# A fused transformer kernel whose TensorE begins with the first tokens' transposes instead of dummy products

### What does this kernel compute?

```python
x = x + attn_a(layernorm(x))   # causal, 16 heads of 64; q, k, v by einsum; softmax; w_o
x = x + ffn(layernorm(x))      # 16 gated experts, top 2 by softmax, and one shared expert
x = x + attn_b(layernorm(x))   # X + P: softmax over all keys, gelu on the heads, Wpost
x = x + ffn(layernorm(x))      # the same experts again
# x: (16, 256, 128); softmax(q k^T / 8) v per head
```

### What does the change do?

Both `fill` steps are taken out of PE's order: the 31 transposes at the start and the 6 between `qk:3` and `qk:0`. PE's first instructions are then those of `x_t:0`, two transposes of the first sequence's normalised tokens. Everything behind keeps its order and its banks; the other engines' orders are untouched. The function `fill` stays defined and isn't called. (The other lines of the table were only wrapped anew.)

```diff
 ORDER = {
     "pe": """
-        fill:31 x_t:0=0 qk:1=1 qk:3=2 fill:6 qk:0=3 qk:2=4 scores:0=5,6 scores:1=7,1 scores:2=3,0 scores:3=4,5 v:1=2
-        v:2=6 qk:4=1 qk:5=4 v:3=5 qk:7=2 v:0=6 x_t:1=7 turn:0=0 qk:6=4 turn:3=3 turn:2=0 scores:5=7,1 scores:4=5,4
...
+        x_t:0=0 qk:1=1 qk:3=2 qk:0=3 qk:2=4 scores:0=5,6 scores:1=7,1 scores:2=3,0 scores:3=4,5 v:1=2 v:2=6 qk:4=1
+        qk:5=4 v:3=5 qk:7=2 v:0=6 x_t:1=7 turn:0=0 qk:6=4 turn:3=3 turn:2=0 scores:5=7,1 scores:4=5,4 turn:1=0 v:6=1
...
```

More of the change, by code:

```diff
@@ L42 @@
     "pe": """
-        fill:31 x_t:0=0 qk:1=1 qk:3=2 fill:6 qk:0=3 qk:2=4 scores:0=5,6 scores:1=7,1 scores:2=3,0 scores:3=4,5 v:1=2
-        v:2=6 qk:4=1 qk:5=4 v:3=5 qk:7=2 v:0=6 x_t:1=7 turn:0=0 qk:6=4 turn:3=3 turn:2=0 scores:5=7,1 scores:4=5,4
-        turn:1=0 v:6=1 qk:9=6 turn:5=5 qk:8=4 qk:10=0 turn:4=3 turn:7=7 turn:6=2 av:0=1 scores:6=4,7 scores:7=2,3
-        scores:8=5,1 scores:9=7,6 turn:8=3 turn:11=2 qk:12=0 turn:10=3 av:2=4 av:1=6 av:3=7 turn:13=4 turn:9=5
-        qk:11=2 out:0=6 out:3 out:1 turn:12=5 v:5=7 turn:15=3 out:2 turn:14=0 scores:11=4,1 scores:12=5,2
@@ L48 @@
[L48 to L72, removed]
@@ L73 @@
-        down:34 down:35""",
+        x_t:0=0 qk:1=1 qk:3=2 qk:0=3 qk:2=4 scores:0=5,6 scores:1=7,1 scores:2=3,0 scores:3=4,5 v:1=2 v:2=6 qk:4=1
+        qk:5=4 v:3=5 qk:7=2 v:0=6 x_t:1=7 turn:0=0 qk:6=4 turn:3=3 turn:2=0 scores:5=7,1 scores:4=5,4 turn:1=0 v:6=1
+        qk:9=6 turn:5=5 qk:8=4 qk:10=0 turn:4=3 turn:7=7 turn:6=2 av:0=1 scores:6=4,7 scores:7=2,3 scores:8=5,1
+        scores:9=7,6 turn:8=3 turn:11=2 qk:12=0 turn:10=3 av:2=4 av:1=6 av:3=7 turn:13=4 turn:9=5 qk:11=2 out:0=6
+        out:3 out:1 turn:12=5 v:5=7 turn:15=3 out:2 turn:14=0 scores:11=4,1 scores:12=5,2 scores:10=0,7 av:5=4 av:6=3
@@ new lines @@
+        av:7=1 av:4=7 turn:18=3 out:5 turn:16=4 turn:17=0 out:6 out:7 turn:19=7 out:4 turn:22=1 qk:15=5 qk:13=2 v:7=6
+        turn:23=7 qk:14=5 v:4=3 x_t:2=1 turn:20=6 scores:15=2,0 scores:13=7,4 scores:14=1,5 turn:21=3 logits:0=0
+        gate_up:1=6 gate_up:2=2 av:9=5 av:11=7 av:10=4 av:8=0 turn:25=1 gate_up:4=3 gate_up:3=5 turn:24=6 gate_up:5=1
+        gate_up:0=7 gate_up:6=0 gate_up:7=4 turn:27=6 turn:30=7 out:10=5 out:8 turn:26=2 turn:28=1 out:11 out:9
+        turn:29=7 turn:31=2 cw_t:0=6 av:12=3 av:15=2 av:13=6 av:14=7 out:12 spread:5=4 spread:3=3 spread:4=1 out:13
@@ new lines @@
+        out:15 out:14 spread:8=0 gate_up:8=6 spread:2=7 spread:6=2 spread:7=3 down:0=1 down:4 down:5 spread:1=4
+        down:3 down:2 down:1 x_t:3=5 down:6 down:7 down:8 gate_up:9=7 logits:1=2 gate_up:11=4 gate_up:10=3
+        gate_up:14=6 gate_up:13=0 gate_up:15=5 x_t:4=1 gate_up:12=2 gate_up:17=7 cw_t:1=3 gate_up:16=4 spread:10=0
+        qk:17=1 spread:11=3 spread:15=5 spread:13=2 qk:16=0 spread:12=6 qk:18=5 v:8=3 scores:17=2,1 scores:16=7,0
+        scores:18=3,5 qk:20=4 spread:17=1 qk:19=6 down:10=0 down:11 spread:16=1 down:15 down:13 spread:14=7 down:17
@@ new lines @@
+        scores:19=6,4 scores:20=2,7 turn:32=1 qk:21=5 down:14 down:9 down:16 down:12 turn:34=3 turn:35=6 turn:33=2
+        qk:23=1 v:11=0 qk:22=4 turn:37=5 x_t:5=7 v:10=6 scores:21=0,3 scores:22=4,2 turn:36=6 v:9=5 qk:25=7 qk:26=3
+        turn:38=0 qk:24=5 v:15=1 turn:39=4 scores:23=0,6 scores:24=5,2 av:17=7 av:18=3 av:16=7 turn:43=4 turn:41=0
+        qk:27=7 turn:45=3 v:12=1 turn:40=0 turn:44=3 scores:26=6,7 scores:25=0,2 scores:27=4,5 av:20=1 av:19=3
+        turn:42=7 turn:47=6 qk:29=1 qk:28=2 turn:46=7 qk:30=0 v:14=6 v:13=5 turn:50=7 av:23=4 av:21=3 av:22=2
@@ new lines @@
+        scores:28=1,0 scores:29=5,4 turn:54=3 turn:51=2 turn:48=6 out:21=7 qk:31=3 out:16 out:19 turn:49=6 turn:55=1
+        out:23 out:18 out:17 out:22 turn:53=4 out:20 turn:52=6 scores:31=3,5 scores:30=2,0 av:25=1 av:26=4 av:24=7
+        av:27=6 x_t:6=2 turn:57=0 turn:59=4 turn:58=3 turn:60=6 logits:2=2 gate_up:19=5 gate_up:23=4 turn:61=0
+        gate_up:18=2 turn:63=6 turn:62=3 turn:56=0 gate_up:20=7 av:30=1 av:29=6 av:31=0 av:28=3 cw_t:2=5 gate_up:21=2
+        out:24=0 out:30 out:25 out:31 out:27 spread:21=1 spread:19=3 spread:20=5 spread:23=6 out:28 out:26
@@ new lines @@
+        spread:22=7 out:29 gate_up:24=2 gate_up:22=5 gate_up:26=1 gate_up:25=3 down:21=4 spread:26=0 x_t:7=5 down:18
+        spread:25=2 spread:24=6 down:19 logits:3=5 gate_up:27=6 gate_up:28=1 gate_up:30=7 down:20 gate_up:29=3
+        down:24 down:22 gate_up:32=5 gate_up:31=2 cw_t:3=0 down:25 gate_up:33=1 down:26 spread:29=6 spread:31=3
+        down:23 spread:30=7 spread:28=0 spread:33=2 down:27=1 gate_up:35=7 down:30 spread:35=0 gate_up:34=4
+        spread:32=6 spread:34=5 down:31 down:33 down:29 down:32 down:28 down:34 down:35""",
```

### What did one profiled run look like?

How to read it: one execution, slowest core, us unless ns; L and a number is a source line. 1 busy time by engine, 2 the same in 40 slices (tenths; PEclk the granted TensorE clock), 3 DMA queues, 4 the chain that set the end, 5 groups by cost and what they waited for, 6 DMA issues and landing times.

```text
span 192.3 us, 5006 instructions; the slowest of 8 cores (190.9 to 192.3 us)
## 1 busy us (share of the span) xinstructions
PE 185.2 (96%) x1637; PEld 164.7 (86%) x1637; DVE 151.5 (79%) x536; ACT 132.5 (69%) x424; POOL 81.2 (42%) x122
## 2 busy tenths in 40 slices
PE   6879999999999999999999999999999999999994
PEld 6668897897967987999999988788699697999994
DVE  0269978889999785789999898897499889478681
ACT  3469999999987944024799867799986672853320
POOL 5103776687970862100028165827912780010000
PEclk9999999999999999999999999999999999999999
DMA  6995083000000000000000000000000000000010
GB/s 120 232 407 211 7 176 151 3 2 2 3 2 3 0 3 2 0 3 0 0 3 2 2 3 0 3 0 3 0 2 3 2 0 3 0 0 3 2 31 27
DMA packets 2185, 6.82 MB, mean 35 GB/s; under 512 B 368, under 2 KB 880, under 8 KB 1904
## 3 DMA queue, kind: packets, MB, share of 16 engines
q1 hardware_dynamic: 1728, 5.71, 9.5%
q10 hardware_dynamic: 432, 0.79, 1.7%
HBM read 6.23 MB, written 0.26 MB: 34 GB/s over the span
## 4 chain that ended last, share of the span: by engine, by line
PE 74%; issue 9%; DVE 6%; DMA 5%; ACT 2%; POOL 2%; ACTq 0%; POOLq 0%; DVEq 0%
PE bank L667 13%; PE bank L706 12%; PE bank L679 11%; PE bank L693 10%; PE bank L598 9%; PE bank L600 8%; PE bank L599 8%; DMA raw_w<-in_attn_a 5%; PE bank L758 2%; POOL probs L468 2%; ACT probs L540 1%; DVE probs_t L872 1%; DVE negmax L850 1%; PE bank L620 1%; DVE xn L829 1%
## 5 line engine op out<-in xcount | busy, mean ns | idle before, releaser
L468 POOL TENSOR_TENSOR probs<-probs,rec 128x512 f32<-128x512 f32 x32 | 32.5, 1042 | 31.1 <-DVE rec L865 31.0
L473 POOL TENSOR_TENSOR probs<-probs,rec 128x128 f32<-128x128 f32 x64 | 33.4, 553 | 26.8 <-DVE rec L865 26.6
L872 DVE COPY probs_t<-bank 128x384 f32<-128x384 f32 (+1 forms) x64 | 38.2, 614 | 5.3 <-PE bank L679 5.2
L540 ACT ACTIVATE probs<-bank,negmax 128x256 f32<-128x256 f32 x64 | 29.8, 487 | 5.9 <-DVE negmax L850 5.0
L679 PE MATMUL bank<-ident,probs 128*128 128x128 f32 x224 | 32.2, 276 | 0.5 <-DVE probs_t L872 0.5
L540 ACT ACTIVATE probs<-probs,negmax 128x128 f32<-128x128 f32 x64 | 28.4, 453 | 1.4 <-DVE negmax L858 1.4
L679 PEld LDWEIGHTS bank<-ident,probs 128*128 128x128 f32 x224 | 25.2, 141 | 4.5 <-issue 1.7
L693 PE MATMUL bank<-probs_t,values 128*64 128x256 f32 (+1 forms) x256 | 26.6, 357 | 0.1
L580 ACT ACTIVATE silu_s<-bank 128x256 f32<-128x256 f32 x31 | 11.4, 384 | 20.1 <-DVE raw_e L961 11.3
L693 PEld LDWEIGHTS bank<-probs_t,values 128*64 128x64 f32 x256 | 16.8, 137 | 8.2 <-issue 1.2
L850 DVE TENSOR_REDUCE negmax<-bank 128x2 f32<-128x512 f32 x32 | 20.8, 679 | 2.5 <-PE bank L667 2.5
(11 more groups left out here) (109 smaller groups left out, 443.8 us busy)
## 6 DMA issues: line engine op xcount, KB each, us to landing
raw_e<-in_experts SPq DMA_DIRECT2D x1, 1728.0 KB, 10.0
raw_w<-in_attn_b SPq DMA_DIRECT2D x1, 1536.0 KB, 8.2
raw_w<-in_attn_a ACTq DMA_DIRECT2D x3, 256.0 KB, 7.3
raw_w<-in_attn_a SPq DMA_DIRECT2D x3, 256.0 KB, 9.1
raw_o<-in_attn_a SPq DMA_DIRECT2D x1, 512.0 KB, 10.3
raw_o<-in_attn_b SPq DMA_DIRECT2D x1, 512.0 KB, 11.8
x<-in_x SPq DMA_DIRECT2D x2, 128.0 KB, 6.7
out_x<-x SPq DMA_DIRECT2D x2, 128.0 KB, 1.7
```

Source lines behind the costliest of these rows:

```text
L468: last = eng.tensor_tensor(probs[:, h % PROBS, :, :], probs[:, h % PROBS, :, :], rec[:, h % PROBS, :].unsqueeze(2).to_broadcast([P, TILES, ...
L473: last = eng.tensor_tensor(part, part, rec[:, h % PROBS, t:t + 1].to_broadcast([P, (t + 1) * P]), ALU.mult)
L540: last = eng.activation(probs[:, h % PROBS, t, 0:keys], scored, ACT.Exp, scale=-1.0 if causal else 1.0, bias=negmax[:, h % PROBS, t:t + 1] ...
L872: eng.tensor_copy(probs_t[:, h % TURNS, 0:cols], bank_of("turn", h)[:, 0:cols]).then_inc(turn_taken, 1)
```

### What were the times without the change?

| what | value |
|---|---|
| measured, median of 2 | 195.36 us (193.76 and 196.96) |
| the profiled execution's own time | 194.09 us |
| span of its slowest core, core 2 | 192.3 us |
| span of core 0 | 191.1 us |
| span of core 4, the shortest | 190.9 us |
| PE busy in core 2 | 185.2 us, 96% of the span |
| DVE, ACT, POOL busy | 151.5, 132.5, 81.2 us |
| PE's share of the chain that ended last | 74% |
| mean granted TensorE clock, all cores | 0.998 to 1.000 |

### What happened to the run time?

The edit cost 0.55% of the run time.

The kernel with the change took 196.38 us (median of 43 runs), the kernel before 195.73 us (median of 42, measured anew beside it). Their ratio is 1.0055, with a 95% interval of 1.0028 to 1.0081: slower by 0.55%, or about 1.1 us (0.0055 x 195.7). The verdict at 2% is "same". The slow executions of either kernel, over 1.5% above its fastest or with a die at a lower clock, are left out of the ratio, and the profiled one of after is one of them (197.7 us, since the tokens reached cores 2 and 7 late), so it is read core by core here.

What follows compares the result with a forecast made beforehand. The start was taken as bound by a chain through PE: transposes, products, scores. +1.6 - 0.65 gave about +0.95 us on cores like core 0, perhaps 0.2 on core 2; slowest core +0.2 to 0.9, so 195.8 us, range 193.9 to 197.6.

Steps and rivals of the forecast that it cites:

- A shift of the first scores reaches the end nearly whole: Scores on PE: core 2's began at 13.13 us against core 0's 12.05, and core 2 ended 1.2 us later.
- The real work pays the toll of the slow start, 1.6 us: PE from 6.84 us: without dummies, real work pays the about 1.6 us the 31 dummies lost to a slow beginning.
- Core 2, whose scores waited for a weight piece until 13.13 us, would lose only 0.2 us: Core 2's scores: delayed to 13.0 us, products would still be under the weight piece's 13.13; loss perhaps 0.2 us.
- The 31 dummies give no direct saving, since they end before the tokens are ready: PE's start: dummies end at 6.65 us, transposes waited for normalised tokens until 6.84, so removal saves nothing directly.
- The 6 dummies between the products cost 0.65 us: Between the query and key products, where PE is the limit: taking the 6 out saves 0.65 us.
- The granted clock reads 1.00, so the slow start is no throttle: PE's first microseconds: clock column reads 1.00 throughout, so the 1.6 us loss is the engine's start, not a throttle.
- The way to the other side: Launch start: slowness belongs to the launch, not PE's idleness; only the 0.65 us gain remains, 194.7 us; no separate chance.
- The tail on the slow side: Past the scores: PE's short waits keep it slow, costing several microseconds; slower by over 2% was given 0.07.

### Why was the prediction right, and where its steps were wrong?

The main cause: without the 31 dummy products PE meets its first real work cold and does the two transposes and the first of the four query and key products at about half pace. On core 0 the products and what stood between them took 5.89 us up to the first scores instead of 4.30. With only the 31 taken out the kernel was already 0.94% slower (interval 0.46 to 1.43%), and with four dummies left in their place it was as slow as with none (0.55% for both). Everything behind the first scores takes 179.0 to 179.5 us at the full clock, whatever happened ahead of it, so the loss stands in the total: 0.55%, about 1.1 us.

The forecast of 195.8 us, a small loss of 0.2 to 0.9 us from the 195.36 then known, had the sign right and the main mechanism, real work that pays for a slow beginning. The 196.38 us measured lies in its range (193.9 to 197.6), but that range also held no change at all, and the loss of 1.1 us is above the 0.2 to 0.9. Two of its errors pulled against each other (a toll sized too small, and dummies that already cost time on some cores), so that the small total is in part luck. Step by step:

- **A shift of the first scores reaches the end nearly whole.** This held, and more exactly than said. In the eight traces taken here, 54 of 64 cores end 179.0 to 179.5 us after their first scores; the other ten had a granted clock of 0.81 for most of the rest and took 199.1 to 199.4.
- **The real work pays the toll of the slow start, 1.6 us.** The mechanism held. The term was sized too small: core 0 lost 2.2 us in the products (5.89 against 3.65 at full pace) and 0.3 in the transposes. It also isn't one number: the products took 5.0 to 6.7 us to the scores on seven cores of the trace after (the eighth also waited 1.16 us for a weight piece). Before, the 31 dummies had taken 4.99 us on core 4 and 6.55 on core 1. The 1.6 was worked out from core 2 alone.
- **Core 2, whose scores waited for a weight piece until 13.13 us, would lose only 0.2 us.** This step failed. With four dummies at the start, which left the products as slow as with none, core 2 got its tokens in time (its transposes began at 6.61 us), its scores began at 14.01 without waiting for anything but the products, and it ended at 193.3 us instead of 192.3. The late piece hides no more than 0.99 us of a loss, and the slow pace took more. In the two traces of the change itself core 2 got its tokens late, so they don't show it.
- **The 31 dummies give no direct saving, since they end before the tokens are ready.** This step failed. It was true on core 2 (a wait of 0.18 us), but where the dummies ran slow for longer they ended late and held the transposes up. On cores 0, 1, 3 and 7 the transposes began straight behind the last dummy. Core 1, PE and DVE, first before, then after:

```profile
1.53 6.55 PE L595 MATMUL bank<-ident 128*128 128x128 f32 x31 [1.53 <-POOL minus_half L437]
6.29 0.60 DVE L829 TENSOR_SCALAR xn<-x,moments,root 128x128 f32<-128x128 f32 x2 [0.82 <-POOL root L456]
7.91 0.38 PE L620 MATMUL bank<-ident,xn 128*128 128x128 f32 x2
```

```profile
5.79 0.60 DVE L828 TENSOR_SCALAR xn<-x,moments,root 128x128 f32<-128x128 f32 x2 [0.82 <-POOL root L455]
6.54 0.66 PE L619 MATMUL bank<-ident,xn 128*128 128x128 f32 x2 [6.54 <-DVE xn L828]
```

  DVE began its normalising pass at 6.29 us and the transposes began at 7.91, 1.62 later, where without dummies the gap is 0.75. So 0.9 us were lost there, and by the same reckoning 1.5 us on core 3. Both ended near the slowest core of the kernel before (192.1 us, of 192.3). That fits a toll of 2 us or more on single cores and a measured loss of 1.1, though no run here takes the two effects apart.
- **The 6 dummies between the products cost 0.65 us.** Their own time was right, and where PE starts cold taking them out seems to save about that: the ratio is 1.0055 without them and 1.0094 with them, though the intervals overlap. As a saving to be had anywhere it is wrong: with the 31 kept and the 6 gone the kernel took 213.3 us, 9% more.
- **The granted clock reads 1.00, so the slow start is no throttle.** This reading was wrong. On a core whose tokens came late, after 1.92 us of idling behind its dummies, the column fell to 0.50 and four products started in a microsecond; the change's first products ran at the same four with the column at 1.00. So the pace is that of the 1.2 GHz level, and at the beginning the column can't be taken at its word. The Trainium skill, in "TensorE: Matmul & The Clock Gate", Part 1, says that the throttled state is the default and activity releases it; the paces and the 0.50 here agree.
- **The way to the other side, that the slow start belongs to the launch and not to PE.** It did not happen: in a second trace of the change a core whose first transposes began at 10.22 us still took 5.28 us over the products, where the full pace takes 3.65.
- **The tail on the slow side, that PE's short waits keep it slow past the scores.** It did not happen either: on core 0 seven rows of products started in the last 0.90 us before the scores, the full pace, and what follows took its usual 179.1 us.

### What carries over to other kernels?

Where a kernel is one chain through PE from the start, dummy products that keep PE busy until its data arrive can pay for themselves: here taking out the 31 alone made the kernel 0.94% slower (0.46 to 1.43%), 0.9 to 2.8 us of 195. Count their cost on every core, since they ended late on four of eight. Judge the clock at the start by the pace of like instructions, not by the clock column alone, and measure a pause between dense products before taking it for waste.

### What did the runs show of the hardware that was not expected?

- Sixteen rows of float32 products (128x128 against 128x256) back to back at full pace, followed by the scores, brought pairs of cores to a granted clock of 0.81 from about 12 us to past 160: 14 of 14 runs with the 31 or 37 dummies ahead and none between took 212.8 to 214.2 us. The kernel before, with 0.65 us of transposes of the identity between them, was that long in one of the 26 runs beside them. With the products at the slow pace it was rare too: of the 10 runs with the 31 taken out none was that long, and of the 10 with four dummies one (215.3 us). In the comparison of the change with the kernel before such executions, of 218 to 223 us, came up with both: 3 of 43 and 6 of 42. These took longer than the 14, with mean core clocks down to 0.82 in those of the change against 0.86 in the 14, and no trace of one was kept, so whether it is the same event isn't shown. So a low clock can come without the missing pause; the missing pause brought it every time. The 14 runs are all from one chip, within minutes.
- Small waits went with the full clock. In three traces of kernels without that pause, the five pairs of cores in which neither core waited between its first product and its scores were those at 0.81, and the seven in which at least one core waited 0.18 us or longer, or ran at the slow pace, kept the clock. That is a pattern in twelve pairs and not a test.
- The Trainium skill, in "TensorE: Matmul & The Clock Gate", Part 1, tells of a peak-current limiter that takes a whole die to 13/16 of the clock. The 0.81 here agrees with 13/16. The extent doesn't: in one run cores 0 and 1 had a mean clock of 0.858 and cores 2 and 3 of the same die 1.00 and 0.99, so here it went by pairs, though both pairs of a die can be low at once. In one long execution of the change all four cores of a die were low, again by pairs (mean clocks 0.881 and 0.881, 0.824 and 0.825). No run here measures a current, and why a short pause avoids it stays open.
- The moment at which PE reaches full pace differs by core in one launch: the same 31 dummies took between 4.99 and 6.55 us.
